# Attention with two banks of decay differences for more units, one pass for both banks of sums, and another timetable for splitting, normalization and routing

### Which function is being tuned?

```python
x = x + attn_a(layernorm(x), W)        # 16 heads of 8 channels
x = x + ffn(layernorm(x), gate_w, expert_bias, w1, w2, w3)
x = x + attn_b(layernorm(x), ...)      # gated recurrence over time
x = x + ffn(layernorm(x), gate_w, expert_bias, w1, w2, w3)

# attn_a, per batch and head
S = Q @ K.T                                        # 512 x 512
Z = 2 * log(abs(S) + 1e-7) + log(scale) + log_G[t] - log_G[s]
Z = where(s <= t, Z, -inf);  P = exp(Z - rowmax(Z))
y = (P @ V) / sum(P)

# ffn: softmax over 8 experts, the best two per token
scores = softmax(xf @ gate_w.T);  sel = top_k(scores + expert_bias, 2)
out[token] += (silu(x_e @ w1[e]) * (x_e @ w3[e])) @ w2[e] * score
```

### What does the change do?

Four things are done.

- Differences (`diff_banks`): both banks are used at U = 10 to 54, 59 to 61, 66, 67 and 73 to 79, in turn. Before it was 10 to 34 and 40 to 54, and one bank at all others. Who used BK_T last is now looked up in one list, `bank_t_turns`, so a difference may also wait for a transpose of the layer norm or a step of the routing.
- Sums: ScalarE copies both banks in one activation of 896 columns in slot PAIRS + 3 of a group (before 384 columns in PAIRS + 2 and 512 in PAIRS + 3). TensorE turns all seven blocks in slot 2 PAIRS + 1 (before three there, four in the next), and VectorE combines in that slot. The sums off the diagonal now wait for the whole of the combination before.
- Splitting and normalization: ScalarE's parts are called at slots 1, 2, 8, 9 of a batch (before 1, 2, 5, 6), VectorE's at 4, 5, 12, 13 (before 3, 4, 7, 8), and the division by the norm at 7, 7, 8 (before 8, 9, 10).
- Layer norm and routing inside attention: `IN_HEADS` has new slots, and ScalarE copies the turned rows two slots ahead of TensorE's slot number instead of one, for batches 0 and 1.

```diff
         s_pv = sem("s_pv")
-        s_Oo = sem("s_Oo")
-        s_Od = sem("s_Od")
+        s_O = sem("s_O")
         s_OT = sem("s_OT")
...
             if step in (3, 4):
-                v.wait_ge(s_part, done + 2)
+                v.wait_ge(s_part, done + (1, 3)[step - 3])
                 if n == 0:
...
         AT_OFF, AT_DIA = PAIRS + 3, PAIRS + 4
-        AT_TAKE_OFF, AT_TAKE_DIA = PAIRS + 2, PAIRS + 3
-        AT_TURN_OFF, AT_TURN_DIA = 2 * PAIRS + 1, 2 * PAIRS + 2
+        AT_TAKE, AT_TURN = PAIRS + 3, 2 * PAIRS + 1
         LAST = PAIRS * (GROUPS + 1) + 4
...
-        AT_NORMAL = (8, 9, 10)
+        AT_NORMAL = {7: (0, 1), 8: (2,)}
+        PARTS_SCALAR = {1: 1, 2: 2, 8: 5, 9: 6}
+        PARTS_VECTOR = {4: 3, 5: 4, 12: 7, 13: 8}
         FRONT = {'totals': 1, 'parts': 2, 'rows': {3: 1, 4: 2, 5: 3}, 'differences': 6, 'clear': {1: 5, 3: 6},
...
-        X_TAKEN, X_ENDS = range(35, 40), 55
-        diff_banks = []
+        X_SLOTS = {44: ("turn", 1, 0), 54: ("turn", 1, 1), 56: ("logits", 0), 63: ("ranks", 0), 69: ("number", 0), 80: ("turn", 1, 2)}
+        X_HELD = (55, 56, 57, 58, 62, 63, 64, 65, 68, 69, 70, 71, 72)
+        diff_banks, bank_t_turns = [], []
         for U in range(PAIRS * GROUPS):
             for r in heads_of(U % PAIRS):
-                other = len(diff_banks) % 2 and U not in X_TAKEN and T_STARTS <= U < X_ENDS
+                hh = len(diff_banks)
+                other = U >= T_STARTS and U not in X_HELD and diff_banks[-1] == BK_D
                 diff_banks.append(BK_T if other else BK_D)
-        x_first = max(hh for hh in range(GROUPS * GH) if diff_banks[hh] == BK_T and hh < GH * (X_TAKEN[0] // PAIRS))
-        x_last = max(hh for hh in range(GROUPS * GH) if diff_banks[hh] == BK_T)
+                if other:
+                    bank_t_turns.append(("head", hh))
+            if U in X_SLOTS:
+                bank_t_turns.append(X_SLOTS[U])
+        bank_t_turns.append(X_SLOTS[PAIRS * GROUPS])
...
+        def bank_t_released(what):
...
+            pe, kind = nc.tensor, what[0]
+            if kind == "head":
+                pe.wait_ge(s_E, what[1] + 1)
+            elif kind == "turn":
+                pe.wait_ge(s_xT, norm_number(*what[1:]) + 1)
+            elif kind == "gate":
+                pe.wait_ge(s_sg, what[1] + 1)
+            elif kind == "means":
+                pe.wait_ge(s_ms, what[1] + 1)
+            else:
+                pe.wait_ge({"logits": s_rd, "ranks": s_rk, "number": s_id}[kind], what[1] + 1)
...
         def diff_before(hh):
...
                     pe.wait_ge(s_vz, B)
-                if diff_banks[hh] == BK_T and diff_before(hh) < 0:
+                turn = bank_t_turns.index(("head", hh)) if diff_banks[hh] == BK_T else -1
+                if turn == 0:
                     pe.wait_ge(s_fs, len(BOUND_UNITS))
-                if diff_before(hh) >= 0:
+                elif turn > 0:
+                    bank_t_released(bank_t_turns[turn - 1])
+                elif diff_before(hh) >= 0:
                     pe.wait_ge(s_E, diff_before(hh) + 1)
-                if diff_banks[hh] == BK_T and U >= X_TAKEN[-1]:
-                    pe.wait_ge(s_xT, norm_number(1, 0) + 1)
                 h = 4 * half + r
...
             if G:
-                pe.wait_ge(s_Y, 2 * G - 1)
+                pe.wait_ge(s_Y, 2 * G)
             for n, (i, j) in enumerate(OFF):
...
             pe.wait_ge(s_PD, GH * (G + 1))
-            if G:
-                pe.wait_ge(s_Y, 2 * G)
             for j in range(TB):
...
-        def turn_sums_tensor(G, part2):
+        def turn_sums_tensor(G):
...
             pe = nc.tensor
-            pe.wait_ge(s_Od if part2 else s_Oo, G + 1)
-            bank = BK_DIA if part2 else BK_OFF
-            for k in range(4) if part2 else range(3):
-                ins = pe.transpose(ps[:, bank, P * k:P * k + P], OT[:, (3 if part2 else 0) + k, :], ident[:, :])
+            pe.wait_ge(s_O, G + 1)
+            for k in range(7):
+                bank, at = (BK_OFF, P * k) if k < 3 else (BK_DIA, P * (k - 3))
+                ins = pe.transpose(ps[:, bank, at:at + P], OT[:, k, :], ident[:, :])
             ins.then_inc(s_OT, 1)
...
         def heads_tensor():
...
                 at(U, AT_DIA, diagonal_sums_tensor)
-                at(U, AT_TURN_OFF, lambda G: turn_sums_tensor(G, False))
-                at(U, AT_TURN_DIA, lambda G: turn_sums_tensor(G, True))
+                at(U, AT_TURN, turn_sums_tensor)
                 if U == FRONT['totals']:
...
                                     0x7fffffff, None, ALU.bitwise_and).then_inc(s_A, 1)
-                at(U, AT_TURN_OFF, lambda G: combine_vector(G, False))
-                at(U, AT_TURN_DIA, lambda G: combine_vector(G, True))
+                at(U, AT_TURN, combine_vector)
                 b, k = divmod(U, PAIRS * NG)
...
                     v.memset(ps[:, FRONT['clear'][U], :], 0.0).then_inc(s_zb, 1)
-                if 0 < b < B - 1 and k in (3, 4, 7, 8):
-                    parts_vector(b + 1, k)
-                if b and k in AT_NORMAL:
-                    normal_vector(b - 1, AT_NORMAL.index(k))
+                if 0 < b < B - 1 and k in PARTS_VECTOR:
+                    parts_vector(b + 1, PARTS_VECTOR[k])
+                if 0 < b < B and k in AT_NORMAL:
+                    for n in AT_NORMAL[k]:
+                        normal_vector(b - 1, n)
                 prepare_heads_vector(U)
...
-        def combine_vector(G, part2):
+        def combine_vector(G):
             v = nc.vector
             b, g = divmod(G, NG)
-            v.wait_ge(s_OT, 2 * G + 1 + part2)
-            turned = ps[:, BK_DIA if part2 else BK_OFF, :].rearrange("p (k r c) -> p k r c", r=GH, c=32)[:, :, :, 0:VW]
+            v.wait_ge(s_OT, G + 1)
+            far, near = (ps[:, bank, :].rearrange("p (k r c) -> p k r c", r=GH, c=32)[:, :, :, 0:VW] for bank in (BK_OFF, BK_DIA))
             hs = slice(GH * g, GH * g + GH)
-            if not part2:
-                v.tensor_tensor(tmp[:], turned[:, 0:3], bc(rowf[:, b, 1:TB, hs].unsqueeze(3), [P, 3, GH, VW]), MUL).then_inc(s_Y, 1)
-                return
+            v.tensor_tensor(tmp[:], far[:, 0:3], bc(rowf[:, b, 1:TB, hs].unsqueeze(3), [P, 3, GH, VW]), MUL).then_inc(s_Y, 1)
+            link(v.tensor_copy(YS[:, 0, hs, :], near[:, 0]))
             v.wait_ge(s_Y, 2 * G + 1)
-            link(v.tensor_copy(YS[:, 0, hs, :], turned[:, 0]))
-            v.tensor_tensor(YS[:, 1:TB, hs, :], turned[:, 1:4], tmp[:], ADD).then_inc(s_Y, 1)
+            v.tensor_tensor(YS[:, 1:TB, hs, :], near[:, 1:4], tmp[:], ADD).then_inc(s_Y, 1)
             v.wait_ge(s_Y, 2 * G + 2)
...
-        def take_sums_scalar(G, diagonal):
+        def take_sums_scalar(G):
             a = nc.scalar
-            a.wait_ge(s_pv, 2 * G + 1 + diagonal)
+            a.wait_ge(s_pv, 2 * G + 2)
             if G:
-                a.wait_ge(s_OT, 2 * G - 1 + diagonal)
-            if diagonal:
-                a.activation(OT[:, 3:7, :].rearrange("p k t -> p (k t)"), ps[:, BK_DIA, :], ACT.Copy).then_inc(s_Od, 1)
-            else:
-                a.activation(OT[:, 0:3, :].rearrange("p k t -> p (k t)"), ps[:, BK_OFF, P:512], ACT.Copy).then_inc(s_Oo, 1)
+                a.wait_ge(s_OT, G)
+            a.activation(OT[:, :, :].rearrange("p k t -> p (k t)"), ps[:, BK_OFF:BK_DIA + 1, :].rearrange("p k t -> p (k t)")[:, P:1024],
+                         ACT.Copy).then_inc(s_O, 1)
...
         def heads_scalar():
...
                     decays_scalar(1)
-                if 0 < b < B - 1 and k in (1, 2, 5, 6):
-                    parts_scalar(b + 1, k)
-                at(U, AT_TAKE_OFF, lambda G: take_sums_scalar(G, False))
-                at(U, AT_TAKE_DIA, lambda G: take_sums_scalar(G, True))
+                if 0 < b < B - 1 and k in PARTS_SCALAR:
+                    parts_scalar(b + 1, PARTS_SCALAR[k])
+                at(U, AT_TAKE, take_sums_scalar)
                 prepare_heads_scalar(U, False)
...
         TAIL = [81, 83, 85, 87]
-        IN_HEADS = {'sums0': 31, 'moments0': 32, 'apply0': (34, 35), 'turn0': 37, 'sums1': 51, 'moments1': 52, 'apply1': (54, 55),
-                    'turn1': 57, 'logits': 58,
-                    'softmax': 59, 'exp': 60, 'top': 61, 'first': 62, 'second': 63, 'ranks': 64, 'weigh': 64, 'scale0': 65,
-                    'scale1': 66, 'slots': 65, 'spread': 66, 'spread2': 67, 'high': 67, 'lanes0': 67, 'lanes1': 68, 'number': 69,
-                    'ids': 70, 'experts': 71, 'sums2': 71, 'moments2': 73, 'apply2': (77, 78), 'turn2': 80}
+        IN_HEADS = {'sums0': 31, 'moments0': 32, 'apply0': (34, 39), 'turn0': 44, 'sums1': 48, 'moments1': 49, 'apply1': (50, 51),
+                    'turn1': 54, 'logits': 56, 'softmax': 57, 'exp': 58, 'top': 59, 'first': 60, 'second': 61, 'ranks': 63, 'weigh': 61,
+                    'scale0': 62,
+                    'scale1': 63, 'slots': 63, 'spread': 64, 'spread2': 65, 'high': 65, 'lanes0': 66, 'lanes1': 67, 'number': 69,
```

(22 more changed lines are left out.)

### Where does the old version spend its time?

How to read it: one execution, slowest core, us unless ns; L and a number is a source line. 1 busy time by engine, 2 the same in 40 slices (tenths; PEclk the granted TensorE clock), 3 DMA queues, 4 the chain that set the end, 5 groups by cost and what they waited for, 6 DMA issues and landing times. The chain is left out here.

```text
span 546.5 us, 11489 instructions
## 1 busy us (share of the span) xinstructions
PE 436.5 (80%) x3822; PEld 324.1 (59%) x3822; DVE 334.7 (61%) x800; ACT 334.7 (61%) x640; POOL 310.0 (57%) x333
## 2 busy tenths in 40 slices
PE   3777897887778578798898699885699896699990
PEld 1455675565566445477676577773477774477770
DVE  5979887958967898152661377747277757032211
ACT  2495799879886857656754366455266465245550
POOL 5344475744663327856647577733567752657771
PEclk9796898979889587899999899998699998799995
DMA  6343362343349520211401311112401222142223
GB/s 154 83 107 86 95 132 45 108 78 83 86 91 307 103 79 11 59 35 44 121 29 50 112 40 44 35 30 97 122 29 45 40 40 92 39 130 69 53 51 130
DMA packets 36371, 43.50 MB, mean 80 GB/s; under 512 B 5876, under 2 KB 31276, under 8 KB 36292
## 3 DMA queue, kind: packets, MB, share of 16 engines
q1 hardware_dynamic: 30428, 30.70, 21.1%
q0 software_dynamic: 5888, 12.07, 9.0%
HBM read 25.91 MB, written 15.86 MB: 76 GB/s over the span
## 5 line engine op out<-in xcount | busy, mean ns | idle before, releaser
L1489 POOL DMA_INDIRECT token_out<-ysb,id_out x92 | 93.5, 1016 | 77.8 <-ACT ysb L1648 54.6
L1127 POOL TENSOR_TENSOR PP<-PP,E 128x512 f32<-128x512 f32 x64 | 81.4, 1273 | 83.1 <-ACT PP L1077 82.7
L1708 DVE TENSOR_TENSOR hid<-silu,ps 128x352 f32<-128x352 f32 x92 | 47.7, 519 | 115.9 <-PE ps L1570 83.9
L1077 ACT ACTIVATE PP<-A,feps 128x1024 f32<-128x1024 f32 x80 | 92.4, 1155 | 22.7 <-DVE A L1007 22.6
L1481 POOL DMA_INDIRECT tiled<-scaled_rows,id_in x92 | 90.2, 981 | 26.7 <-issue 22.1
L1007 DVE TENSOR_SCALAR A<-ps 128x1024 int32<-128x1024 int32 x80 | 96.2, 1218 | 13.5 <-PE ps L904 12.8
L1549 ACT ACTIVATE turned<-ps 128x512 f32<-128x512 f32 (+2 forms) x104 | 56.8, 547 | 68.9 <-PE ps L1537 64.9
L1567 PE MATMUL ps<-room,turned 128*128 x184 | 76.6, 499 | 12.7 <-ACT silu L1641 10.5
L1583 PE MATMUL ps<-room,turned 128*128 x552 | 79.4, 281 | 3.6 <-ACT ysb L1648 3.3
L1583 PEld LDWEIGHTS ps<-room,turned 128*128 128x128 f32 x552 | 70.3, 195 | 5.7 <-issue 5.3
L1570 PE MATMUL ps<-room,turned 128*128 x184 | 73.2, 481 | 0.0
(11 more groups left out here) (224 smaller groups left out, 662.5 us busy)
## 6 DMA issues: line engine op xcount, KB each, us to landing
parts<-room SPq DMA_DIRECT2D x32, 128.0 KB, 2.4
scaled_rows<-xT SPq DMA_DIRECT2D x8, 512.0 KB, 2.7
yb<-token_out SPq DMA_DIRECT2D x8, 512.0 KB, 4.9
QS<-parts SPq DMA_DIRECT2D x21, 192.0 KB
KS<-parts SPq DMA_DIRECT2D x21, 192.0 KB
room<-in_L_ffn_w_dram SPq DMA_DIRECT2D x2, 1408.0 KB, 8.2
tiled<-scaled_rows,id_in POOLq DMA_INDIRECT x92, 2.8
token_out<-ysb,id_out POOLq DMA_INDIRECT x92, 2.4
```

The lines of the kernel that those rows point to most:

```text
L1077: a.activation(PP[:, G % 2, 2 * p:2 * p + 2, :].rearrange("p k t -> p (k t)"), A[:, U % 3, :], ACT.Square, bias=feps[:, G // NG:G // NG + ...
L1127: g.tensor_tensor(w, w, E[:, hh % 4, :], MUL).then_inc(s_PD, 1)
L1489: g.indirect_dma_start(yr_d[m], bass.IndirectOffsetOnAxis(ap=id_out[:, m % 2, s:s + 1], axis=0), ysb[:, J % OUTS, :], None).then_inc(s_ret ...
L1708: v.tensor_tensor(hid[:, J % 2, 0:HID], silu[:, J % 2, :], ps[:, BK_B + J % 2, 0:HID], MUL).then_inc(s_hid, 1)
```

### How fast was the old version?

| | before |
|---|---|
| median of 3 runs | 548.4 us (548.29 to 549.33) |
| the profiled execution | 548.24 us, span 546.5 us |
| TensorE matmul busy | 436.5 us (80%) |
| VectorE busy | 334.7 us (61%) |
| ScalarE busy | 334.7 us (61%) |
| GpSimd busy | 310.0 us (57%) |
| first and last start of the absolute value of a unit (L1007) | 37.7 and 219.3 us |

### Did it help?

About level: a run takes 0.45% more time than it did.

The change made the kernel slower by about half a per cent: 551.4 us median (548.55 to 560.23, 29 runs) against 549.33 us (545.87 to 551.95, 29 runs) of the kernel before, measured again beside it. The ratio is 1.0045, with a 95% interval of 1.0024 to 1.0065. Forecast were 542.0 us, between 536.0 and 548.0. The profiled execution took 552.71 us, with a span of 550.9 us.

The account below looks back on a forecast made before the run. No single engine was taken to bound attention; late in it a loop of waits sets the time. Terms of 2.8 + 4 + 3 + 1 - 3, about 7.5 us, were taken as 6.5, giving 542.0 us, between 536.0 and 548.0.

Parts of the forecast that it names:

- The new slots of layer norm and routing: Layer norm and routing inside attention: the forecast gave their new slots no term and no size.
- One activation and one visit for both banks of sums: Attention's sums: 2.8 us less ScalarE work, 4 us less waiting, against perhaps 3 us more VectorE waiting for seven transposes.
- More units with two banks of differences: Attention's differences: saves a third to a half of TensorE's 17.6 us waiting for exponentials, partly behind VectorE: 3 us.
- The new slots for splitting and normalization: Splitting of queries and keys and division by the norm in attention: worth 1 us or so.
- The way to a slower kernel that was named: Attention: VectorE awaits seven transposes, 16 times 0.6 us more; differences await layer norm copies; about 552 us; slower 0.13.
- The sum: Whole kernel: 2.8 + 4 + 3 + 1 - 3, given as about 7.5 us gained, taken as 6.5.
- an earlier end of attention is passed on whole: Jobs behind attention: they follow in order, so each microsecond that attention ends earlier should shorten the kernel in full.

### Why was the prediction wrong?

Forecast was a gain of 6.5 us; the kernel became 2.5 us slower (0.45%, 0.24 to 0.65). The main cause is the new timetable, in two places. The splitting of queries and keys in its late slots costs 4.4 us when it alone is put into the kernel before, since its result reaches TensorE through memory and comes too late. The new slots of layer norm and routing turn a gain of 4.2 us from the second bank into a loss of 4.4. The forecast had the first at a small gain and the second at nothing. Term by term, each measured with that part alone put into the kernel before (a unit is one of attention's 80 pieces of work, 20 to a batch):

- **One activation and one visit for both banks of sums** was put at 2.8 us less ScalarE work, 4 us less waiting and 3 us more waiting of VectorE: 3.8 us gained. It gains 3.1 us (0.57%, 0.31 to 0.83). One activation takes 918 ns for 494 and 602, ScalarE's wait for the sums halves (10.4 to 5.7 us), and VectorE's waits for the transposes grow by 3.2 us (7.6 to 10.8). The size was right. The way was not shown: other waits grew (TensorE's and ScalarE's for absolute values by 3.8 and 5.3 us), attention ended 1.0 us later in the profiled execution, and its gain lay behind attention, where nothing was changed. So it may be luck that the sum fits.
- **More units with two banks of differences** was put at 3 us, a third to a half of TensorE's 17.6 us of waits for exponentials. With layer norm of batch 1 and routing in their old slots it gains 4.2 us (0.76%, 0.46 to 1.06), with the two small stages (an earlier division, a later turn of batch 0) that belong to it, and attention ends 3.7 us earlier. The waits for exponentials shrink by a quarter (17.6 to 13.4 us). This step was about right.
- **The new slots for splitting and normalization** were put at 1 us gained. VectorE's two waits for ScalarE's parts, 4.1 and 1.5 us in the kernel before, do vanish, but the slots of the splitting alone cost 4.4 us (0.80%, 0.52 to 1.09). The step priced the splitting on the engines that do it and not on the path to its reader: the parts are stored and reloaded through memory, and this path had about 6 us of slack. Moved 10.7 us later, with a reload that now takes 10.3 us, it stopped TensorE for 9.7 us at the first unit of batch 2, and the engines behind it with it. This step failed.
- **The new slots of layer norm and routing** had no term of their own; the forecast priced the bank and passed over the slots. This is the other step that failed, and the dearer one: banks and slots together cost 4.4 us (0.80%, 0.51 to 1.08) where the banks with the old slots gain 4.2. (Both of these kernels have the collision of splitting and division told below, so it is not what sets them apart.) Half of it goes with two hand-overs: VectorE's slot numbers stood in the very slot in which TensorE makes the ranks, and ScalarE's scaling one slot behind the weights, after which TensorE stood 5.5 us. One slot more for each brought the loss of 0.80% to 0.01%. The other 4.2 us or so, from there to the gain of 0.76%, lie in the rest of these slots; which ones was not tried.
- **The way to a slower kernel that was named**, VectorE standing for seven transposes and differences for layer norm copies, is not what happened: in the changed kernel those waits are 6.2 us against 7.6 before, and 0.2 us for the copies. The 552 us that were given for it came near the 551.4 measured by chance.
- **The sum** is 7.8 us with the terms as given, not 7.5.

The parts nearly add up, with one exception. One visit (-0.57%) and banks with slots (+0.80%) give +0.09% together, as the changed kernel with the splitting in its old slots shows, where +0.23% would be the sum, within the intervals. The late splitting costs 0.80% alone but only 0.36 points on top of the others. Part of the reason is a second thing that its slots do. The change moved the division by the norm into slot 7 of a batch, where VectorE's part of the splitting used to be. With the old slots of the splitting the two meet: VectorE waits 2.15 us for ScalarE's part and then divides for 2.1 us, and between units 47 and 48 that kernel loses 3.0 us, where the changed one wins 1.1. So the late splitting clears one place and blocks another.

That an earlier end of attention is passed on whole was not borne out: of 7.0 us of lag at the first of the 92 jobs behind attention 4.3 are left at the 88th.

The clock has a share. Around the stop the changed kernel's windows show it (length, busy us of PE, PEld, DVE, ACT and POOL, granted clock, DMA share, GB/s):

```profile
110.00:118.00 8.00, 7.72 (x125) 6.03 (x124) 6.58 (x9) 8.00 (x12) 5.04 (x5) 0.82 0.54 145
118.00:128.00 10.00, 0.30 (x11) 0.20 (x3) 0.40 (x1) 3.16 (x5) 1.73 (x2) 0.75 0.78 157
128.00:132.00 4.00, 4.00 (x26) 3.19 (x25) 2.45 (x2) 2.19 (x4) 0.49 (x1) 0.50 0.88 117
132.00:140.00 8.00, 7.75 (x132) 5.93 (x131) 5.93 (x8) 5.45 (x9) 3.33 (x3) 0.92 0.36 57
```

TensorE works 0.30 of 10 us at 118 to 128, and in the next 4 us its granted clock is 0.50, that is 1.2 of 2.4 GHz, so that six score matmuls take 1.01 instead of 0.61 us. The Trainium skill, "TensorE: Matmul & The Clock Gate", Part 1, says that an idle array drops to 1.2 GHz and is back at 2.4 GHz once it has been busy for a while; this trace agrees. What the clock adds to the stop was not measured by itself.

The kernel before has such a stretch too, just ahead of unit 39, and the changed kernel's lead arises there:

```profile
112.45 0.61 PE L931 MATMUL ps<-QS,xh 102*128 102x128 bf16 x4 [2.21 <-ACT E L1086]
112.50:118.30 5.80, 5.80 (x33) 4.80 (x33) 1.96 (x4) 3.95 (x7) 2.54 (x2) 0.50 0.40 73
```

TensorE stands 2.21 us for an exponential that must free the one bank, and then is busy without a gap for 5.8 us at 0.50. With two banks at these units the kernel does not stand there, and from unit 36 to 39 it goes from 0.9 us behind to 4.2 us ahead. By these rows the second bank may gain as much by the clock that it keeps up as by the wait that it removes: 5.8 us of work at 0.50 would take 2.9 us at 1.00, an estimate.

### What carries over to other kernels?

Before a stage is moved to another slot, follow its output to its last reader, through memory where it goes there, and compare the shift with the slack of that whole path: the saved waits of the engines on the way say nothing of it. Give each hand-over between engines that run in a fixed order at least one slot between writer and reader, and count what the writer's engine has in front of it in that slot. When one stage moves into a slot, look at what else stands there. And a change of several parts is judged part by part: here two parts gain 0.6 and 0.8 per cent, and three numbers in a timetable cost 0.8.

### What did the runs show of the hardware?

The reload of one half batch is six transfers of 192 KB and one of 24 KB from one queue. In the kernel before, no other reload ran beside it, and its traffic was over at most 9.1 us after the first issue, at 135 GB/s with the 16 DMA engines 0.68 busy (106.87 to 116.00 us). In the changed kernel, with the next half batch's reload issued 4.5 us behind it, the first use came 10.3 us after the first issue; both together moved 157 GB/s with the engines 0.78 busy (118 to 128 us).

The store's eight transfers of 128 KB, issued one behind the other from SyncE, landed 2.4 us after their issue in the median. The Trainium skill, "DMA: Bandwidth & Descriptors", "Anatomy of one DMA — SWDGE (gpsimd) path", gives a fixed cost of about 2.0 us and the bytes at 436 GB/s for transfers issued from GpSimd, which makes 2.3 us for 128 KB, an estimate; these transfers from another engine come near it.

The changed kernel's times spread more than those of the kernel before, 548.55 to 560.23 us against 545.87 to 551.95, and they go with the mean granted clock of the execution: the five executions at 0.889 to 0.891 took 555.04 to 560.23 us, the eight at 0.911 to 0.917 took 548.55 to 552.02. Whether the stop on the transfer is what lets the clock differ so was not shown.
